# One tile of tokens conditioned and projected ahead of the others, with the query and key columns of the weights loaded first

### What does this kernel compute?

```python
def block(x, session_ids, seq_lens, channel_counts, adapter_ids, ...):
    # conditioning: one 32x64 matrix per session, picked by id, masked by channel count
    W, b = W_sess[session_ids], b_sess[session_ids]
    h = gelu(einsum('bct,bch->bht', x * cmask, W) + b)            # exact gelu
    a = (einsum('bht,hs->bst', h, W2) + b2) * tmask               # 32 tokens x 512

    # attention: 32 heads of 16, rotary, causal, and a gated prefix of 10 adapter rows
    q, k, v = split(a @ w_attn.T)
    ak, av = split(adapter_wte @ w_attn.T)[1:]
    q, k = rope(q), rope(k)
    y = softmax(causal(q @ k.T / sqrt(16))) @ v
    y = y + gating * (softmax(q @ ak.T / sqrt(512)) @ av)
    x = x + y @ w_proj.T

    # one 512x512 matrix per batch, picked by id, then a quantised layer
    z = einsum('bsi,boi->bso', x, lora_weight[adapter_ids])
    z = round(z / in_scale) * in_scale @ (w_ffn * w_scale).T + bias
    return x + round(z / out_scale)
```

### What was edited?

Tile 0 alone is conditioned, turned and projected to queries and keys at the start; the conditioning of tiles 1 to 3 is placed between the steps of tile 0's attention. The constants are loaded in two parts, a first one of 42 columns for the setup and the rest later; the session matrices move from ScalarE's queue to the sync engine's. The query and key columns of `w_qkv` are loaded ahead (four loads), and the value columns after all of x (one load). The tables for the hidden weights go to four banks and are placed in three steps. The values of tile t are projected in round t, not in round t - 1. GpSimd no longer spreads keys (ScalarE does two of the four parts); it makes the low halves of the value columns and of `w_proj`, in quarters. VectorE makes the low half of `w_ffn` in quarters in round 1. Four of the 1 MB matrices, not three, go to the memory of the query and key columns, and two of these are started earlier in round 2. Of the 20 warm-up matmuls 9 are left, all at the start.

```diff
-LATE = 3
+LATE = 4
-WARM, WARM_ON = 14, 6
+WARM = 9
...
         def _(sp):
             sp.dma_start(ints[:, :], ints_d).then_inc(ints_in, 16)
-            sp.dma_start(cst[:, :], cst_d).then_inc(cst_in, 16)
...
-                sp.dma_start(wq_raw[:, c, :], wq_src[:, c, :]).then_inc(wq_in[c], 16)
+                sp.dma_start(wq_raw[:, c, 0:2 * CH], wq_src[:, c, 0:2 * CH]).then_inc(wq_in[c], 16)
+            sp.dma_start(wsess[:, :, :], w_sess.rearrange("(k s) c h -> (s c) k h", k=2)).then_inc(sess_in, 16)
             load_x(0)
+            sp.dma_start(cst[:, CST_FIRST:CST], cst_d[:, CST_FIRST:CST]).then_inc(cst_in, 16)
+            load_wq(0)
             load_x(1)
-            load_wq(0)
+            for c in range(1, KC):
+                load_wq(c)
             load_x(2)
-            load_wq(1)
             load_x(3)
-            load_wq(2)
-            load_wq(3)
+            sp.dma_start(wq_raw[:, :, 2 * CH:], wq_src[:, :, 2 * CH:]).then_inc(wv_in, 16)
...
             def prefix(c):
                 pe.wait_ge(wq_in[c], 16)
+                pe.wait_ge(wv_in, 16)
...
-            for n in range(WARM_ON):
-                pe.matmul(ps[:, B_MIX, :], warm[:, 0:P], warm[:, :], start=True, stop=True)
             hidden(0)
             hidden(1)
             condition(0)
             turn_a(0)
-            condition(1)
-            turn_a(1)
             queries_keys(0)
             hidden(2)
-            values(0)
+            condition(1)
+            for c in range(KC):
+                prefix(c)
+            turn(0)
+            turn_a(1)
             turn_prefix()
             hidden(3)
-            turn(0)
+            scores(0)
             condition(2)
+            queries_keys(1)
+            prefix_scores(0)
+            values(0)
+            condition(3)
             turn_a(2)
-            condition(3)
+            turn(1)
+            attend(0)
+            turn_prefix_weights(0)
             turn_a(3)
-            for t in range(TILES):
+            turn_values(0)
+            project(0)
+            for t in range(1, TILES):
                 scores(t)
                 prefix_scores(t)
-                if t:
-                    turn_x(t - 1)
+                turn_x(t - 1)
                 if more:
                     queries_keys(t + 1)
-                if t:
-                    adapt(t - 1)
+                values(t)
+                adapt(t - 1)
                 attend(t)
                 turn_prefix_weights(t)
-                if more:
-                    values(t + 1)
...
         def _(act):
-            act.dma_start(wsess[:, :, :], w_sess.rearrange("(k s) c h -> (s c) k h", k=2)).then_inc(sess_in, 16)
+            act.dma_start(cst[:, 0:CST_FIRST], cst_d[:, 0:CST_FIRST]).then_inc(first_in, 16)
...
         def _(pool):
-            for c in range(KC):
-                split_values(c)
-            rope(0)
+            done(pool, "rope_k", 0)
+            for c in range(KC):
+                wv_low(c)
...
             for n in range(3):
                 fetch_lora(n)
-            spread_keys(0)
-            for t in range(TILES):
+            wp_low(0)
+            wp_low(1)
+            rope(1)
+            wp_low(2)
+            wp_low(3)
+            normalise_prefix(0)
+            done(pool, "att_done", 0, GROUPS)
+            pool.wait_ge(S["wp_low"], KC)
+            fetch_lora(3)
+            for t in range(1, TILES):
                 normalise_prefix(t)
                 if more:
                     rope(t + 1)
-                if t and more:
+                if t + 2 == TILES:
+                    for n in range(BATCH - LATE, BATCH - LATE // 2):
+                        fetch_lora(n)
+                if more:
                     done(pool, "y2_done", t - 1)
                     done(pool, "pat_done", t)
+                    if t == 1:
+                        pool.wait_ge(S["wf_low"], KC)
+                        fetch_lora(4)
                     for n in range(SLOTS + BPT * (t - 1), min(SLOTS + BPT * t, BATCH - LATE)):
                         fetch_lora(n)
-                if more:
-                    spread_keys(t + 1)
                 if t + 2 == TILES:
-                    done(pool, "v_done", TILES - 1)
-                    for n in range(BATCH - LATE, BATCH):
+                    for n in range(BATCH - LATE // 2, BATCH):
                         fetch_lora(n)
```

More of the change, by code:

```diff
@@ L34 @@
 MASKED = -1.0e30
-WARM, WARM_ON = 14, 6
+WARM = 9
 _layout, _at = {}, 0
-for _name, _n in (("ident", P), ("causal", TOK), ("cos", 2 * HD), ("sin", 2 * HD), ("head8", HPC), ("head4", HPG), ("blk4", BPT),
-                  ("blk2", 2), ("tok", 1), ("part", 1), ("sess", 2), ("same_c", TOK), ("blk80", P), ("rep80", HPC * AD)):
+for _name, _n in (("tok", 1), ("part", 1), ("sess", 2), ("blk4", BPT), ("blk2", 2), ("same_c", TOK), ("ident", P), ("causal", TOK),
+                  ("cos", 2 * HD), ("sin", 2 * HD), ("head8", HPC), ("head4", HPG), ("blk80", P), ("rep80", HPC * AD)):
     _layout[_name] = (_at, _at + _n)
     _at += _n
-CST = _at
+CST, CST_FIRST = _at, _layout["ident"][0]
 def constants():
@@ L143, in build @@
         select = [t[:, :, :].rearrange("p c n -> p (c n)") for t in (qT, kT)]
-        inside = [work[:, :], select[1], o[0][:, :], o[1][:, :]]
+        wv = [sb("wv_hi", [P, KC, CH], F32R), sb("wv_lo", [P, KC, CH], F32R)]
         with ExitStack() as early:
             se = lambda name, shape, dt=F32: early.enter_context(nc.sbuf_tensor("s_" + name, shape, dt))
-            wq = [se("wq_hi", [P, KC, 3 * CH], F32R), se("wq_lo", [P, KC, 3 * CH], F32R)]
+            wqk = [se("wqk_hi", [P, KC, 2 * CH], F32R), se("wqk_lo", [P, KC, 2 * CH], F32R)]
             g = [se("g_even", [P, 2, CH]), se("g_odd", [P, 2, CH])]
-        late = sb("late", [P, 2 * LATE, KC * CH])
+        late = sb("late", [P, LATE, KC * CH])
         yh, yl = sb("yh", [P, KC, P], F32R), sb("yl", [P, KC, P], F32R)
@@ L266, in hidden @@
                 pe.wait_ge(x_in[t], 16)
-                pe.wait_ge(S["w_placed"], 1)
-                if t >= 2:
-                    done(pe, "gelu_done", t - 1, 2)
+                pe.wait_ge(S["w_placed"], 1 if t == 0 else 3)
+                if t == 3:
+                    done(pe, "k_kept", 0)
                 for j in range(2):
                     r = slice(HID * j, HID * (j + 1))
-                    m = pe.matmul(ps[:, B_H[t] + j, :], wbd[r, t, :, :].rearrange("p a h -> p (a h)"), x1[r, t, :], start=True, stop=True)
+                    m = pe.matmul(ps[:, B_H[t][j], :], wbd[r, t, :, :].rearrange("p a h -> p (a h)"), x1[r, t, :], start=True, stop=True)
                 m.then_inc(S["h_done"], 1)
@@ L315, in queries_keys @@
                 done(pe, "at_high", t)
+                if t == 1:
+                    done(pe, "gelu_done", 3, 2)
                 for c in range(KC):
                     if t == 0:
-                        prefix(c)
                         pe.wait_ge(S["hi_w"], c + 1)
@@ L326, in values @@
                 if t == 0:
-                    done(pe, "at_low", 1)
-                    pe.wait_ge(S["v_split"], KC)
+                    done(pe, "a_out", 2)
                 for c in range(KC):
+                    if t == 0:
+                        pe.wait_ge(S["v_low"], c + 1)
                     m = product_in(t, 2, c, False)
@@ L356, in turn_prefix @@
                         pe.wait_ge(S["keys_turned"], 1)
-                    m = pe.transpose(ps[:, B_Y, AD * c:AD * (c + 1)], work[r, chunk(c % 2)], cst[r, r.start:r.stop])
+                    m = pe.transpose(ps[:, B_Y, AD * c:AD * (c + 1)], work[r, chunk(c % 2)], ident[r, r.start:r.stop])
                     if c == 1:
@@ L401, in turn_prefix_weights @@
                 done(pe, "norma_done", t)
+                if t == 0:
+                    done(pe, "a_out", 3)
                 for c in range(KC):
@@ L448, in turn_x @@
                 last(pe, "scaled", t)
+                if t == 0:
+                    done(pe, "at_low", 3)
                 for k in range(parts(t)):
@@ L500, in _ @@
             pe.wait_ge(sess_in, 16)
-            pe.wait_ge(S["selected"], 1)
-            for t in range(TILES):
-                for k in range(2):
-                    m = pe.matmul(ps[:, B_Y, HID * t:HID * (t + 1)], select[k][:, chunk(t)],
+            for k in range(2):
+                pe.wait_ge(S["selected"], k + 1)
+                for t in range(TILES):
+                    m = pe.matmul(ps[:, B_W[t], 0:HID], select[k][:, chunk(t)],
                                   wsess[:, k, :], start=(k == 0), stop=(k == 1), skip_group_check=True)
[L506 to L509, removed]
-            for n in range(WARM_ON):
-                pe.matmul(ps[:, B_MIX, :], warm[:, 0:P], warm[:, :], start=True, stop=True)
+                    if k == 1 and t != 1:
+                        m.then_inc(S["w_chosen"], 1)
+                if k == 0:
+                    pe.wait_ge(bias_in, 16)
+                    pe.wait_ge(S["onehot_ready"], 1)
```

(91 more changed lines are left out.)

137 lines of the change are left out of this document (60 added, 77 removed).

### What does the profiler show before the change?

How to read it: one execution, slowest core, us unless ns; L and a number is a source line. 1 busy time by engine, 2 the same in 40 slices (tenths; PEclk the granted TensorE clock), 3 DMA queues, 4 the chain that set the end, 5 groups by cost and what they waited for, 6 DMA issues and landing times.

```text
span 145.9 us, 2927 instructions; the slowest of 8 cores (140.3 to 145.9 us)
## 1 busy us (share of the span) xinstructions
PE 128.4 (88%) x1230; PEld 87.3 (60%) x1230; DVE 88.1 (60%) x156; ACT 52.0 (36%) x83; POOL 52.1 (36%) x49
## 2 busy tenths in 40 slices
PE   6849976999977999795999999999999969799980
PEld 2247312645524877774856886883798645687570
DVE  1083029926555989949988083987629298443263
ACT  0210094603189471790500376230147332313010
POOL 7036999400870024412024763002578601003000
PEclk9975589999999999999999999999999999999999
DMA  5879925990059600052800299920039999970102
GB/s 55 233 202 311 356 100 149 223 342 9 0 182 429 258 0 4 2 193 94 270 22 0 40 305 353 423 109 0 0 103 339 308 294 317 431 303 2 72 7 72
DMA packets 7421, 25.22 MB, mean 173 GB/s; under 512 B 2280, under 2 KB 2672, under 8 KB 5360
## 3 DMA queue, kind: packets, MB, share of 16 engines
q0 software_dynamic: 2304, 16.78, 32.2%
q1 hardware_dynamic: 3936, 8.15, 18.4%
q10 hardware_dynamic: 1168, 0.11, 0.6%
HBM read 23.98 MB, written 1.05 MB: 172 GB/s over the span
## 4 chain that ended last, share of the span: by engine, by line
PE 62%; DVE 11%; ACT 7%; issue 7%; POOL 7%; DMA 4%; SPq 0%; DVEq 0%; ACTq 0%; POOLq 0%
PE ps L309 22%; PE ps L465 7%; PE ps L491 5%; DMA s_cst<-in_cst_d 4%; PE ps L443 4%; PE ps L272 4%; POOL s_lora L962 3%; PE ps L504 3%; PE ps L414 2%; POOL s_late L962 2%; PE ps L511 2%; PE ps L403 2%; ACT s_vbd L586 2%; PE ps L340 2%; PE ps L386 1%
## 5 line engine op out<-in xcount | busy, mean ns | idle before, releaser
L309 PE MATMUL ps<-s_wq_hi,s_ath 128*128 128x512 f32 x48 | 19.9, 414 | 0.0
L309 PE MATMUL ps<-s_wq_hi,s_atl 128*128 128x512 f32 x48 | 18.9, 394 | 0.0
L309 PE MATMUL ps<-s_wq_lo,s_ath 128*128 128x512 f32 x48 | 18.8, 391 | 0.0
L962 POOL DMA_INDIRECT s_lora<-in_w_lora,s_lora_rows x13 | 12.5, 962 | 11.5 <-DVE s_wf_lo L770 5.7
L465 PE MATMUL ps<-s_lora,s_work 128*32 128x512 f32 (+1 forms) x112 | 14.6, 564 | 1.3 <-DMA s_lora<-in_w_lora,s_lora_rows 1.3
L948 POOL TENSOR_TENSOR s_pa<-s_pa,s_sma 128x320 f32<-128x320 f32 x4 | 3.0, 740 | 32.4 <-DVE s_sma L822 32.4
L939 POOL TENSOR_TENSOR s_kbd<-s_kbd 128x512 f32<-128x512 f32 x4 | 7.2, 1791 | 15.2 <-DVE s_kbd L788 15.2
L309 PEld LDWEIGHTS ps<-s_wq_hi,s_ath 128*128 128x128 f32 x48 | 9.0, 188 | 4.0 <-issue 2.0
L309 PEld LDWEIGHTS ps<-s_wq_hi,s_atl 128*128 128x128 f32 x48 | 9.0, 188 | 2.0
L309 PEld LDWEIGHTS ps<-s_wq_lo,s_ath 128*128 128x128 f32 x48 | 9.0, 189 | 1.6
L465 PEld LDWEIGHTS ps<-s_lora,s_work 128*32 128x32 f32 x112 | 4.7, 109 | 8.8 <-issue 7.6
(11 more groups left out here) (146 smaller groups left out, 281.4 us busy)
## 6 DMA issues: line engine op xcount, KB each, us to landing
s_lora<-in_w_qkv SPq DMA_DIRECT2D x4, 768.0 KB, 12.6
s_x<-in_x SPq DMA_DIRECT2D x4, 256.0 KB, 7.8
s_lora<-in_w_proj SPq DMA_DIRECT2D x1, 1024.0 KB, 7.4
s_lora<-in_w_ffn SPq DMA_DIRECT2D x1, 1024.0 KB, 11.7
out_rows<-s_o_even SPq DMA_DIRECT2D x2, 256.0 KB, 3.6
s_ws<-in_w_scale SPq DMA_DIRECT2D x1, 256.0 KB, 8.6
s_bi<-in_bias SPq DMA_DIRECT2D x1, 256.0 KB, 9.8
out_rows<-s_o_odd SPq DMA_DIRECT2D x1, 256.0 KB, 9.8
```

The lines of the kernel that those rows point to most:

```text
L309: m = pe.matmul(ps[:, third, :], (ath, atl)[a][:, t, c, :], wq[b][:, c, third * CH:(third + 1) * CH], start=(c == 0 and n == 0), stop=(c = ...
L962: pool.indirect_dma_start(table(n), None, lora_src, bass.IndirectOffsetOnAxis(ap=lora_rows[:, n:n + 1].bitcast(U32), axis=0)).then_inc(arr ...
```

### How long did it take before?

| what | before |
|---|---|
| time, median of 3 runs (lowest to highest) | 148.06 us (147.82 to 148.47) |
| the profiled execution: its time, and the span of its slowest core | 148.19 us, 145.9 us |
| spans of the 8 cores | 140.3 to 145.9 us |
| busy time over the span: TensorE, VectorE, ScalarE, GpSimd | 128.4, 88.1, 52.0, 52.1 us |
| the chain that ended last, by engine | TensorE 62%, VectorE 11%, ScalarE 7%, GpSimd 7%, issue 7%, DMA 4% |
| bytes moved by DMA | 25.22 MB, of which 16.78 MB are the batches' own matrices |
| TensorE idle ahead of its work in 0 to 25 us, in 25 to 40 us | 6.2 us, 0.0 us |

### What was predicted before the run?

The start was taken as bound by a chain of loads and small steps, with TensorE nearly always busy from about 25 us; 13.5 us gained and 1.5 us lost sum to 12 us, giving 136.0 us, range 130.5 to 143.5.

### Faster or slower?

The edit saved 2.8% of the run time.

The changed kernel took 145.52 us (median of 4 runs, 143.49 to 146.91) against 148.24 us before on the same chip. The ratio is 0.972 with an interval of 0.964 to 0.980, so it is about 4 us faster, not 12; the forecast range ended at 143.5 us. The profiled execution took 143.49 us with a span of 141.5 us on its slowest core, 4.4 us less than before. Some executions in this study were disturbed (the cores of a die at a lower clock): the ratios leave them out, the traces of the kernels with table 4 earlier, with the constants in one load and with tile 1 ahead again come from such executions, and there readings of all eight cores are compared, or of cores with a like clock.

The account below looks back on a forecast made before the run.

Parts of the forecast that it names:

- Loading a small part of the constants first: Setup: waits for 21 KB of constants instead of 243 KB that landed at 7.1 us, put 3.5 us earlier.
- Hidden products at about 8 us: Start: the first tile needs half of 3.48 us of hidden products, at about 8 instead of 16.25 us.
- Queries and keys from about 13 to 19 us, scores of tile 0 at about 27: Start: queries and keys end near 19 instead of 33.9 us; tile 0's scores open at about 27 instead of 45.84.
- the way to slower: Start: the half clock stays through the queries and keys with less warming, 5.5 us; slower overall had chance 0.08.
- not 13.5: Tile 1's scores: open near 51 instead of 64.5 us, 13.5 us gained.
- 24 us between the scores of tiles 0 and 1: Stretch of 18.7 us before: takes in conditioning of tiles 2 and 3 (about 2.3 us) and a GpSimd chain.
- a wait of some 3 us for GpSimd's prefix weights: Between the scores of tiles 0 and 1: TensorE waits some 3 us for prefix weights, behind GpSimd's low halves and fetches.
- 1.5 us lost after that: Later rounds: added values and VectorE's feed-forward low half, less GpSimd's shorter hold on the shift, lose 1.5 us.
- The 2.8 us of values in the last stretch: Last round: takes in 2.8 us of values.
- The 3 us that I took off for GpSimd's shorter run of fetches: Last round: GpSimd's fetches hold its shift up about 3 us less.
- a way to slower: Each round: fetches held behind the feed-forward split leave the second tile's matrices late; part of the 150 us slower case.

### Why was the prediction wrong in size?

The kernel became faster, by 2.8% where 8% was forecast. The main cause of the gain is the order: tile 1 is no longer conditioned between the turning of tile 0 and tile 0's queries and keys. With that alone put back the kernel took 149.1 us, 1.001 of the time before (0.994 to 1.008), against 145.5 us and 0.972 with the change. Ahead of the queries and keys tile 1's steps go from engine to engine and each one waits; behind them they fill TensorE's time while VectorE rotates. In the mean of the eight cores the scores of tile 0 opened 11.9 us earlier, those of tile 1 7.0 us, and the cores ended 3.9 us earlier; with tile 1 back in its place the scores of both tiles opened 3.9 us later than in the changed kernel. The other 3 us at tile 1's scores come from the rest of the change, whose parts were not all tried alone, and the later rounds, 3.0 us longer, used them up. Loading a small part of the constants first, which I gave 3.5 us, did start the setup 2.95 us earlier in the mean, but little of that arrived: with the constants in one load VectorE started 1.8 us later and the scores of tile 0 opened 0.7 us later.

Point by point:

- **"Hidden products at about 8 us"**: 7.38 us on the slowest core. Right.
- **"Queries and keys from about 13 to 19 us, scores of tile 0 at about 27"**: this is the first step that failed. On a core whose clock stayed full it came nearly true (14.65 to 20.7 us, scores at 27.57). On the slowest core they ran from 16.4 to 24.9 us and the scores opened at 31.74 us, 4.2 us later, mostly because TensorE's clock stood at half from about 12 to 22 us, after a stretch in which it was busy 0.19 of 2 us. The forecast knew the half clock before the change and named it as the way to slower, but the sum had it at full speed. The queries and keys took 8.48 us there and 6.05 us on the core at full clock, which is 2.4 of the 4.2 us; the steps ahead of them lost 1.3 us in the same way, and the x of tile 1 came 0.5 us later. The start was also set against the wrong mark. Before the change the slowest core had itself lost 5.6 us to the core at full clock, through later constants and a half clock in its setup, and the forecast counted these as gained: on the core at full clock in both kernels tile 1's scores opened at 51.15 us, as forecast, but 7.7 us earlier than before and not 13.5. With warm-up matmuls in the gaps the queries and keys ran at full clock on all eight cores and the latest opening was 28.86 us. The Trainium skill, page "TensorE: Matmul & The Clock Gate", section "HAM oscillation — how this bites in real kernels", tells of the same pattern, a wait for a transfer between matmuls after which the clock has fallen. The trace agrees, with 8.48 against 6.05 us for the same products.
- **"24 us between the scores of tiles 0 and 1"**: 23.57 us, right in size, by luck. The reason was not the one given, a wait of some 3 us for GpSimd's prefix weights: TensorE was busy 3.25 us more, and the longest wait, 0.95 us, was for ScalarE's copy of the values. GpSimd's low halves took 1.28 us each, not the 1.7 us read before.
- **"1.5 us lost after that"**: the second step that failed; from the scores of tile 1 to the end the slowest core took 4.8 us more. The 2.8 us of values in the last stretch were sized right. The 3 us that I took off for GpSimd's shorter run of fetches were never there: the chain that ended last ran through those fetches before, but in that round TensorE had stood only 1.28 us for a table and 0.17 us for GpSimd, and VectorE's shift of the last tile began 1.85 us behind the opening of its scores before and 2.40 us behind it after. And the tables came late, which the forecast had named as a way to slower and left out of its sum: TensorE waited 1.20 us for those of tile 1 and 2.12 us for those of tile 2. The second wait comes from two tables for the last tile that are put into the queue ahead of tile 2's own: with these two fetched behind tile 2's, the wait fell from 1.7 to 0.15 us in the mean of eight cores, and the kernel took 142.4 us. The Trainium skill, page "DMA: Bandwidth & Descriptors", section "Two DMAs through the same engine are not ordered", says that the descriptors within one queue of a DMA engine start in order; this run agrees, since only the order of issue was changed. The first wait can't be had so cheaply: with tile 1's first table fetched earlier it vanished on all cores, but the second wait grew in its place, and the kernel took 145.95 us.

Together: on the slowest core 4.3 us are missing at the scores of tile 1, most of it the clock, and 3.3 us in the rounds behind, 7.6 of the 12 us forecast; 4.4 us are left in the spans.

One thing stays open. With the clock kept at full by warm-up matmuls through the first queries and keys the time did not fall (143.73 us in the profiled execution, 143.49 us in that of the changed kernel), since TensorE then stood 0.8 to 2.5 us inside tile 0's scores on seven of eight cores, and at tile 1's scores the 1.7 us gained in the mean were gone. On each of the seven a 16 KB load of the instruction queue had begun at 28.1 to 29.4 us, and TensorE went on 1.2 to 1.6 us after it had landed; on the eighth core this load began before the scores, and TensorE did not stand. That fits a wait for instructions, but no run changed the load alone. So what the full clock is worth in time was not measured.

### What carries over to other kernels?

Look for steps of a second tile that lie in the first tile's serial chain, and move them to where another engine is busy with the first tile; but count the work that moves on both sides of the cut. Price the start on the slowest core at the clock that its own gaps will give it, not at the clock of a dense stretch. An engine on the chain that ended last gives back only what the bottleneck engine stood there, and a transfer "started earlier" is paid for by whatever it stands ahead of in the queue.

### What did the runs show of the hardware that was not expected?

- The same program on the same chip kept TensorE's full clock on some cores and not on others: in the changed kernel two of eight cores ran the first queries and keys at full clock throughout, and spans ranged from 135.4 to 141.5 us. Nor is it a matter of the core: core 6 took 6.06 us for these products there, and 8.54 and 8.51 us in two other kernels with the same start.
- With 16 more matmuls at the start, TensorE stood 0.8 to 2.5 us after 62 of 64 products of one group on seven of eight cores, with no releaser in the profile and at the same instruction on each. On each of the seven it went on 1.2 to 1.6 us after a 16 KB load of the instruction queue had landed.
- The granted clock of a trace can leave out the start: with the constants in one load, core 6 shows a mean of 0.996, but its record begins at 13.2 us, and eight products that took 1.99 us at full clock took 3.57 us ahead of that.
